# Another order of the work between the attention pipeline and the expert pass, on one NeuronCore

**Trace summary.** How to read it: one execution, slowest core, us unless ns; L and a number is a source line. 1 busy time by engine, 2 the same in 40 slices (tenths; PEclk the granted TensorE clock), 3 DMA queues, 4 the chain that set the end, 5 groups by cost and what they waited for, 6 DMA issues and landing times.

```text
span 1773.1 us, 38933 instructions
## 1 busy us (share of the span) xinstructions
PE 1603.7 (90%) x10530; PEld 1255.1 (71%) x10531; DVE 1430.1 (81%) x2915; ACT 1168.8 (66%) x1947; POOL 964.7 (54%) x844
## 2 busy tenths in 40 slices
PE   3789999999999999999998638999999999999997
PEld 3457767767676767777776527888888888888886
DVE  3678999999999999999999775676667666766665
ACT  2467887888887878787877744555555555555554
POOL 3475878787878777777776441332333233323323
PEclk8799999999999999999999868999999999999999
DMA  5455453535353535444445142333333333333332
GB/s 166 118 147 131 130 148 107 147 105 146 106 144 108 143 109 139 113 138 114 134 112 193 38 176 54 55 52 52 55 53 54 52 55 52 54 52 55 52 52 33
DMA packets 144483, 174.80 MB, mean 99 GB/s; under 512 B 18096, under 2 KB 128944, under 8 KB 139440
## 3 DMA queue, kind: packets, MB, share of 16 engines
q1 hardware_dynamic: 118128, 137.94, 28.2%
q0 software_dynamic: 25728, 35.67, 11.5%
q10 hardware_dynamic: 576, 0.56, 0.1%
HBM read 102.98 MB, written 70.59 MB: 98 GB/s over the span
## 4 chain that ended last, share of the span: by engine, by line
PE 55%; DVE 21%; issue 9%; ACT 4%; DMA 1%; DVEq 1%; POOL 0%; POOLq 0%; ACTq 0%; SPq 0%
PE ps_st L1683 12%; PE ps_st L1708 11%; PE ps_job L1718 7%; DVE mx L1058 6%; PE ps_job L1450 5%; PE ps_job L1722 4%; PE ps_job L1478 3%; PE ps_sm L1699 3%; PE ps_job L1537 3%; DVE mid_mem L1028 3%; PE ps_sm L1515 2%; DVE mid_mem L1183 2%; PE ps_st L1496 2%; PE ps_sm L1692 2%; DVE stage_mem L1028 2%
## 5 line engine op out<-in xcount | busy, mean ns | idle before, releaser
L745 POOL DMA_INDIRECT out_rows<-ysb,xb x136 | 212.0, 1559 | 499.8 <-DVE ysb L1395 465.1
L1058 DVE TENSOR_REDUCE mx<-ps_sm 128x2 f32<-128x512 f32 x512 | 335.8, 683 | 30.2 <-PE ps_sm L1515 29.6
L997 ACT CAST wd_parts<-wd_all 128x1024 fp32r x136 | 142.8, 1050 | 290.2 <-PE ps_job L1722 290.0
L1028 DVE TENSOR_TENSOR wd_parts<-wd_all,wd_parts 128x1024 fp32r<-128x1024 f32 x136 | 166.7, 1226 | 204.8 <-ACT wd_parts L997 204.5
L785 ACT ACTIVATE att_mem<-ps_st 128x1024 f32<-128x1024 f32 x256 | 264.4, 1035 | 3.3 <-PE ps_st L1496 2.3
L1683 PE MATMUL ps_st<-wg_high,xb_T 128*128 x544 | 206.1, 419 | 9.7 <-issue 7.6
L1708 PE MATMUL ps_st<-wu_high,xb_T 128*128 x544 | 204.6, 417 | 0.0
L1515 PE MATMUL ps_sm<-scores_mem 96*128 96x256 bf16 x1024 | 185.5, 277 | 13.5 <-DVE mx L1058 7.1
L1450 PE MATMUL ps_job<-mid_mem 128*128 128x256 f32 x736 | 177.1, 383 | 0.0
L628 POOL TENSOR_TENSOR mid_mem<-stage_mem 128x512 f32<-128x512 f32 x64 | 86.6, 1353 | 164.0 <-ACT stage_mem L772 163.7
L704 POOL DMA_INDIRECT sorted_rows<-hrow,slots x128 | 129.1, 1009 | 82.6 <-DVE slots L1248 42.8
(11 more groups left out here) (206 smaller groups left out, 3833.3 us busy)
## 6 DMA issues: line engine op xcount, KB each, us to landing
scores_mem<-k_parts SPq DMA_DIRECT2D x384, 64.0 KB, 2.4
xb<-sorted_rows SPq DMA_DIRECT2D x136, 136.0 KB, 2.1
k_parts<-stage_mem SPq DMA_DIRECT2D x32, 384.0 KB
q_parts<-stage_mem SPq DMA_DIRECT2D x32, 384.0 KB
scores_mem<-q_parts SPq DMA_DIRECT2D x32, 384.0 KB, 5.0
stage_mem<-in_xT SPq DMA_DIRECT2D x32, 256.0 KB, 2.8
scores_mem<-q_parts SPq DMA_DIRECT2D x32, 256.0 KB, 5.5
mid_mem<-in_xT SPq DMA_DIRECT2D x32, 256.0 KB, 2.7
```

The costliest lines, as they stand in the source:

```text
L745: pool.indirect_dma_start(out=out, out_offset=bass.IndirectOffsetOnAxis(ap=xb[:, n.par, ROW_ID:ROW_ID + 1].bitcast(U32), axis=0), in_=ysb[ ...
L997: act.copy(wd_parts[:, :, 0], wd_all[:, bass.ds(column, 2 * FF)].rearrange("p (k d) -> p k d", k=4)).then_inc(f_wh.sem, 1)
L1028: return v.tensor_tensor(o, a, b, op)
L1058: v.tensor_reduce(mx[:, :, h], ps_sm[h % 2][:], AX.X, ALU.max).then_inc(v_max.sem, 1)
```

**Starting point.**

| | before |
|---|---|
| device time, median of three | 1776.75 us |
| profiled execution, its own device time | 1774.88 us |
| span of the profiled execution | 1773.1 us |
| PE busy, share of the span | 1603.7 us, 90% |
| DVE busy | 1430.1 us, 81% |
| ACT busy | 1168.8 us, 66% |
| POOL busy | 964.7 us, 54% |

**Task.**

```python
x = x + attention(cond(x, cond_1024))            # 16 heads of 16, rotary q, k, v; outputs rotated back, then Wo
# recurrence over the 256 tokens of a batch, by feature
f = sigmoid(x @ W_f.T + b_f); i = sigmoid(x @ W_i.T + b_i)
s = f + i + EPS; f = f / s; i = i / s
info = i * (x @ W_h.T + b_h)
lc = cumsum(log(f + EPS)); padded = [0, lc]
hidden = cumsum(exp(lc[-1] - padded[:-1]) * info) + exp(lc) * cond_1024
# experts: the two largest logits of 8 choose experts and weights
logits = hidden @ gate_w
for e in range(8):
    out += combine[:, e] * ((silu(hidden @ gate_proj[e]) * (hidden @ up_proj[e])) @ down_proj[e])
x = x + out
```

**Patch.** It reorders the drain on four engines. The output rotation of the last batch (`last_rope_outputs`) and the normalising of its two gates (`last_normal_gates`) run on VectorE and not on GpSimd, and the logarithm of its forget gate waits for the forget gate alone, through a new semaphore. `gate_low(2)`, `gate_low(3)` and `up_low(0)` come after the block tables, `up_low(1)` and `up_low(2)` after the first block's transposed rows; the other pieces move inside the drain. On ScalarE the high parts are placed otherwise, and `retention` and `decays` of the last batch go ahead of `shares(last(1))`. The load of the fourth part of the down weights is issued ahead of the pad stores and waits for `v_new`, `a_ln` and the last store of `x1`.

```diff
@@ -412,6 +412,7 @@
         ps_y = ps_job
         tables_ready, pads_in, tail_zeroed = sem("tables_ready"), sem("pads_in"), sem("tail_zeroed")
         ends_ready = sem("ends_ready")
+        last_forget = sem("last_forget")
         f_w, f_wrow = sem("f_w"), event("f_wrow")
         pads_made = sem("pads_made")
         xb_in, added = transfer("xb_in", 1, XBUF), transfer("added", 1, XBUF)
@@ -587,15 +588,14 @@
 
             all_steps(sp, step_and_weights)
 
-
+            sp.wait_ge(v_new.sem, v_new.of(last(0)))
+            sp.wait_ge(a_ln.sem, a_ln.of(last(0)))
+            sp.wait_ge(x1_stored.sems[last(0).par], x1_stored.of(last(0)))
+            load_experts(wd_all, w_down, PARTS - 1, down_w_in)
             sp.wait_ge(ends_ready, 1)
             for e in range(PAD_HALF):
                 row = sp.value_load(at_i[0:1, e:e + 1], min_val=0, max_val=SORTED - P)
                 sp.dma_start(sorted_rows[bass.ds(row, P), :], pad_rows[:]).then_inc(pads_in, 16)
-            sp.wait_ge(pe["lg"].sem, pe["lg"].of(Batch(None, NB - 1)))
-            sp.wait_ge(pe["hid"].sem, pe["hid"].of(Batch(None, NB - 1)))
-            sp.wait_ge(x1_stored.sems[Batch(None, NB - 1).par], x1_stored.of(Batch(None, NB - 1)))
-            load_experts(wd_all, w_down, PARTS - 1, down_w_in)
             sp.wait_ge(pads_in, 16 * NE)
             sp.wait_ge(tail_zeroed, 32)
             sp.wait_ge(tables_ready, 1)
@@ -721,10 +721,8 @@
 
             def drain():
                 normal_gates(last(1))
-                rope_outputs(last(0))
                 scatter(last(3))
                 scatter(last(2))
-                normal_gates(last(0))
                 scatter(last(1))
                 scatter(last(0))
 
@@ -864,7 +862,10 @@
             def retention(d):
                 if d.there:
 
-                    act.wait_ge(g_gate.sem, g_gate.of(d))
+                    if d.i is None and d.offset == NB - 1:
+                        act.wait_ge(last_forget, 1)
+                    else:
+                        act.wait_ge(g_gate.sem, g_gate.of(d))
 
                     if d.has(1):
                         act.wait_ge(v_cum.sem, v_cum.of(d.back(1)))
@@ -954,27 +955,27 @@
                 admit(last(1))
                 forget(last(1))
                 exp(last(0), 7)
+                outputs(last(0), 3)
                 gate_high(0)
-                outputs(last(0), 3)
                 gate_high(1)
-                gate_high(2)
                 residual_rows(last(1))
                 retention(last(1))
                 hidden_rows(last(2))
-                gate_high(3)
                 turned_outputs(last(0))
+                gate_high(2)
                 decays(last(1))
                 shares(last(2))
+                gate_high(3)
                 up_high(0)
                 admit(last(0))
                 forget(last(0))
                 hidden_rows(last(1))
                 residual_rows(last(0))
                 up_high(1)
+                retention(last(0))
+                decays(last(0))
                 shares(last(1))
-                retention(last(0))
                 up_high(2)
-                decays(last(0))
                 up_high(3)
                 shares(last(0))
                 hidden_rows(last(0))
@@ -1290,6 +1291,27 @@
 
             all_steps(v, step, [(steps, V_STEPS * UNROLL)], DRAIN)
 
+            def last_rope_outputs():
+                c = last(0)
+                v.wait_ge(v_tr.sem, v_tr.of(c))
+                v.wait_ge(g_v.sem, g_v.of(c))
+                v.wait_ge(g_o.sem, g_o.of(c.back(1)))
+                flat = o_norm[:].rearrange("p c f -> p (c f)")
+                tt(t1[:], flat, ro[:, 0], ALU.mult).then_inc(v_steps, 1)
+                tt(t2[:], flat, ro[:, 1], ALU.mult).then_inc(v_steps, 1)
+                v.wait_ge(v_steps, steps.up(2))
+                v.wait_ge(pe["aro"].sem, pe["aro"].of(c.back(1)))
+                to = o_rope[:].rearrange("p c (h a i) -> p (c h) a i", h=NH, a=2)
+                t1v, t2v = (t[:].rearrange("p (g i a) -> p g i a", i=HALF, a=2) for t in (t1, t2))
+                tt(to[:, :, 0], t1v[:, :, :, 0], t1v[:, :, :, 1], ALU.add).then_inc(v_steps, 1)
+                v.wait_ge(v_steps, steps.up(1))
+                tt(to[:, :, 1], t2v[:, :, :, 0], t2v[:, :, :, 1], ALU.add).then_inc(g_o.sem, 1)
+
+            def last_normal_gates():
+                v.wait_ge(v_rc.sem, v_rc.of(last(0)))
+                tt(fg[:], fg[:], rc[:], ALU.mult).then_inc(last_forget, 1)
+                tt(ig[:], ig[:], rc[:], ALU.mult).then_inc(g_gate.sem, 1)
+
             def drain():
                 scaled_info(last(2))
                 cumulate_info(last(2))
@@ -1298,36 +1320,35 @@
                 reciprocal(last(1), 0)
                 reciprocal(last(1), 1)
                 take_ranks(last(3))
-                gate_low(0)
+                places(last(3))
                 normalise(last(0), 0)
                 normalise(last(0), 1)
-                gate_low(1)
+                last_rope_outputs()
+                take_logits(last(2))
                 new_info(last(1))
-                places(last(3))
-                take_logits(last(2))
+                top_two(last(2))
                 cumulate(last(1))
-                gate_low(2)
-                top_two(last(2))
-                gate_low(3)
+                gate_low(0)
                 residual(last(0))
                 scaled_info(last(1))
                 cumulate_info(last(1))
                 add_decayed(last(1))
                 take_ranks(last(2))
                 places(last(2))
+                gate_low(1)
                 gate_sum(last(0))
                 reciprocal(last(0), 0)
                 reciprocal(last(0), 1)
+                last_normal_gates()
+                cumulate(last(0))
+                new_info(last(0))
                 take_logits(last(1))
                 top_two(last(1))
-                take_ranks(last(1))
-                new_info(last(0))
-                places(last(1))
-                cumulate(last(0))
                 scaled_info(last(0))
                 cumulate_info(last(0))
                 add_decayed(last(0))
-                up_low(0)
+                take_ranks(last(1))
+                places(last(1))
                 take_logits(last(0))
                 top_two(last(0))
                 take_ranks(last(0))
@@ -1382,8 +1403,9 @@
             v.tensor_scalar(exp_tab[:], ps_job[0][:, NBLK:2 * NBLK], float(NE - 1), float(2 * FF), ALU.min, ALU.mult
             ).then_inc(tables_ready, 1)
             v.tensor_copy(blk_e[:], ps_job[0][:, NBLK:2 * NBLK]).then_inc(tables_ready, 1)
-            up_low(1)
-            up_low(2)
+            gate_low(2)
+            gate_low(3)
+            up_low(0)
             def ffn(n_x, n_g, n_d, n_y):
                 if n_d.there:
                     column = v.value_load(exp_tab[0:1, bass.ds(n_d.index, 1)], min_val=0, max_val=(NE - 1) * 2 * FF)
@@ -1399,6 +1421,8 @@
                     high, low = (xb_T[:, n_x.par % 2, part].rearrange("p c t -> p (c t)") for part in range(2))
                     tt(low, ps_tx[:, 0:2 * P], high.bitcast(F32), ALU.subtract).then_inc(f_xT.sem, 1)
                     if n_x.i is None and n_x.offset == 0:
+                        up_low(1)
+                        up_low(2)
                         up_low(3)
                 if n_d.there:
                     v.wait_ge(f_guT.sem, f_guT.of(n_d))
```

**Effect.** About level: a run takes 0.37% less time than it did.

The changed kernel took 1769.89 us (median of five executions, 1768.49 to 1773.02) where the kernel before took 1776.75 us (now also five, 1775.16 to 1779.83): ratio 0.9963, 95% interval 0.9950 to 0.9975. That is 6.9 us less. The forecast was 1771.0 us.

What follows compares the result with a forecast made beforehand. No engine is full between loop and expert pass; a chain of single operations sets the time. Terms -6.3 (last scatter's start), -3.8 (landing) and +4.7 us (stall, clock) sum to -5.4 us; predicted 1771.0 us, range 1765.5 to 1776.0 us.

Steps and rivals of the forecast that it cites:

- its sum, 5.4 us gained: Whole kernel: -6.3 us at the last scatter's start, -3.8 us at its landing, +4.7 us coming back: -5.4 us.
- Both halves: Drain and expert-pass start: first rows ready about 10 us earlier; 4.7 us comes back before and during the up matmuls.
- The residual 5 us earlier: Drain, last batch: rotation near 2.6 us on VectorE, outputs copied before weight casts, subtraction gone; residual ends about 5 us earlier.
- Another 2.5 us from the gates on VectorE and the logarithm ahead of the other batch's shares: Drain, last batch's gates: these add about 2.5 us, so its slots come some 7.5 us earlier.
- The last scatter's start only 6.3 us earlier: GpSimd, end of drain: the scatters before the last group come no earlier, so 6.3 us is counted, not 7.5.
- Landing after 4 us and not 7.8: Last scatter, issue to landing: with the last megabyte of down weights loaded early, 4 us for 7.82: 3.8 us more gained.
- the way to a slower kernel, about 1779 us: Drain: VectorE subtractions slow GpSimd's scatters, landing does not shorten, rotation gains only 2 us; with the stall, about 1779 us.
- 3.7 us of stall ahead of the first up matmuls and 1 us of slower clock: Expert-pass start: three subtractions, 6.8 us less about 3 us of gate matmuls, stall TensorE; a later clock rise may cost 1 us.

**Why the prediction was right, and where its terms were off.**

The forecast was 1771.0 us (its sum, 5.4 us gained, gives 1771.4); 1769.89 us was measured, 6.9 us gained, 0.37% with an interval of 0.25 to 0.50%. The main cause is a shorter chain: no engine is full in the drain, and from the last batches' gates to the first sorted row the chain of single operations became 10.6 us shorter (the first row's transposes begin 54.28 us after the gate sum of the last-but-one batch, an operation that no kernel here moves, and not 64.87). Of that 4.3 us came back at the start of the expert pass, 3.6 us of them because subtractions that had stood in the drain were moved to where TensorE waits for them. Both halves were foreseen. What is left at the first output matmul is 6.25 us in the traces; from the gate sum to the end of the span it is 6.73 us. All distances below are counted from that gate sum.

- *The residual 5 us earlier, by a rotation of 2.6 us on VectorE in place of 5.8 us on GpSimd and one subtraction fewer ahead of it.* It ended 4.85 us earlier, the rotation took 2.2 us. The engine is the smaller part of this: with the rotation alone put back on GpSimd it took 4.2 us, not 5.8, and the residual ended only 1.9 us later. The rest goes with the order of the work. In the kernel before, the rotation's first product on GpSimd took 3.26 us beside a subtraction, against 1.27 us with the rotation alone put back, and the residual stood about 1 us behind another subtraction. With the weight splits put back between these operations the residual ended 6.1 us later although the rotation stayed on VectorE.
- *Another 2.5 us from the gates on VectorE and the logarithm ahead of the other batch's shares.* The last batch's slots came 7.67 us earlier, 2.8 us more than the residual. With the two gate products alone back on GpSimd the logarithm ended 2.2 us later: it then waits for two products of 1.26 us, and on VectorE for one of 0.7 us. The new place of the logarithm was not undone alone. In the kernel before, it began 0.44 us after the second product had ended, behind the other batch's shares and a table load; with the products alone back on GpSimd, 0.03 us after. So its place is worth about 0.4 us, an estimate.
- *The last scatter's start only 6.3 us earlier, because GpSimd issues the last-but-one batch's four scatters no earlier.* It began 6.9 us earlier, 0.8 us less than the slots gained. Those four did bind: all eight ran in one row, with 0.30 us between. But they began 0.7 us earlier (37.65 us and not 38.37), which the forecast left out.
- *Landing after 4 us and not 7.8, because the last megabyte of down weights is out of the way.* The number came true, 4.30 us, and that is partly luck: the reason is only partly the one given, and a cost that the sum left out came with it. With that load alone put late again the landing took 6.38 us, so the load is worth 2.1 us and not 3.8. Of the other 1.4 us, 0.55 go with the load's issue, 0.30 us behind the last scatter's start in the kernel before and 0.25 us ahead of it in this one, and 0.9 with a load that landed more slowly before; why it did stays open. The cost left out: a subtraction that ran as the last scatter started stretched it from 0.97 to 2.84 us. With the subtractions made to wait for that scatter, the first row's transposes came 1.1 us earlier. The forecast had named subtractions that slow GpSimd's scatters as the way to a slower kernel, about 1779 us; they act, but take back 1.1 us and not the whole gain.
- *3.7 us of stall ahead of the first up matmuls and 1 us of slower clock.* The stall was 3.6 us: with two of the three late subtractions replaced by copies on ScalarE, which was idle, it went. The stretch from the first up matmul to the first output matmul was then 0.7 us shorter, 6.35 us and not 7.09, but no run shows that the stall causes this. Two kernels with the same stall (the one with the late load and the one whose subtractions wait for the last scatter) needed 6.44 and 6.47 us, and the one with the splits put back, which has no stall, 4.95 us, since TensorE's clock had risen already at the first up matmul. So the moment of the rise moves from one execution to another by more than the 1 us forecast.

Below, the stretches of the changed kernel (us; busy time of PE, PEld, DVE, ACT, POOL; then the granted clock). TensorE works at 0.50, its level of 1.2 GHz, through the gate matmuls, stands almost idle for 4 us, and then does the up matmuls of the first block at 0.50 and part of the next at a mean of 0.67. Here it is at 0.67 from 2.8 to 5.8 us after its first up matmul. Without the stall it was at 0.91 from 2.6 to 5.6 us, but with the same stall, in the kernel whose subtractions wait for the last scatter, it was at 0.89 from 2.8 to 5.8 us.

```profile
1062.00:1065.00 3.00, 2.43 (x6) 1.95 (x7) 3.00 (x3) 1.11 (x1) 0.00 (x0) 0.50 0.50 134
1065.00:1069.00 4.00, 0.92 (x4) 0.32 (x2) 4.00 (x3) 1.91 (x3) 0.00 (x0) 0.50 0.35 104
1069.00:1072.00 3.00, 2.83 (x7) 2.28 (x8) 0.27 (x1) 0.00 (x0) 0.00 (x0) 0.50 0.00 0
1072.00:1075.00 3.00, 3.00 (x14) 2.45 (x13) 1.92 (x2) 0.58 (x2) 0.00 (x0) 0.67 0.00 0
```

The parts do not add up to the whole: undoing the splits' move, the gates, the late load and the rotation one at a time costs 3.9, 2.15, 1.9 and 1.8 us at the first output matmul, 9.8 us together against a gain of 6.25. One reason is that they share the same waits. Another is that the undoing of the splits' move also set one subtraction ahead of the last-but-one batch's ranks, where the kernel before had none, and so began the last batch's scatters 2.0 us later than their slots asked for. Less that, the splits' move is worth about 1.9 us, an estimate, and no part is clearly the largest.

The clock tells only the kernel with the splits put back from the changed one (ratio 1.0005, 0.9991 to 1.0020, against 0.9963); the other parts were read from the traces, and their times lie in overlapping intervals. Clock and traces do not agree in full. Against the kernel before, the changed kernel gained 6.6 us by its ratio and 6.7 us by its trace, but each of the six variants gained 1.7 to 5.0 us less by its ratio than by its trace. With one trace for each kernel, and the start of the drain moving by 4.9 us among them, what makes this difference stays open; part of the 6.9 us may be luck of the five executions.

**What to carry to other kernels.**

In a serial tail, look at each engine's queue as one list: a step moved to a faster engine can still stand behind filler work on that engine, so see to the filler too, and filler comes back as a stall where its result is first needed. Price it there: the filler that you send, less the time in which TensorE has other work before the first use (here 6.8 less 3 us). Before moving work to cover a transfer, see which instructions start while it runs: here a 2.28 us two-input VectorE operation that was running when GpSimd started a scatter delayed that scatter by 1.9 us. And when an experiment puts work back, check that it lands where it was: one subtraction in a new place cost about 2 us here.

**What the runs showed of the hardware.**

GpSimd and VectorE held each other up, and which started first mattered. A scatter that started while a 2.28 us subtraction with both inputs in SBUF ran took 2.84 us in the changed kernel, against 0.97 us alone. In the kernels with the late load, with the splits put back and with two late subtractions replaced it was 2.83 us, with the gate products on GpSimd 2.71 us, and with the rotation there 2.54 us. In the changed kernel that scatter ended at 1055.80 us, about 0.9 us after the first subtraction (half of the 4.48 us of the pair from 1052.67). In the kernel before, the last scatter began first, 0.53 us ahead of the subtraction, and took 0.97 us.

```profile
1056.32 0.97 POOL L704 DMA_INDIRECT sorted_rows<-hrow,slots  x1 [0.30 <-issue]
1056.85 4.48 DVE L1028 TENSOR_TENSOR wu_low<-stage_mem,wu_high 128x2048 fp32r<-128x2048 f32 x2
```

GpSimd's product of 128x512 took 3.26 us where a subtraction ran beside it and 1.27 us where none did. The other way round, a product that began 0.05 us ahead of a subtraction took 1.27 us, and the subtraction 3.36 us in place of 2.28. These are rows of the kernel before.

```profile
1007.05 1.27 POOL L661 TENSOR_TENSOR mid_mem<-mid_mem 128x512 f32<-128x512 f32 x1 [11.80 <-DVE mid_mem L1099]
1007.10 3.36 DVE L1028 TENSOR_TENSOR wg_low<-gate_mem,wg_high 128x2048 fp32r<-128x2048 f32 x1
```

The Trainium skill, "SBUF — State Buffer", section "Who interferes with whom", says that a VectorE instruction with two inputs in SBUF contends with a GpSimd instruction that reads SBUF, and that the order of issue decides which one blocks. By that rule the held scatters and products are what should happen, and these traces agree, with 2.84 against 0.97 us for a held scatter, 3.26 against 1.27 us for a held product, and 3.36 against 2.28 us for a held subtraction. The same section infers that such a two-input operation leaves the writing of DMA descriptors alone; here an indirect DMA issued from GpSimd was held by one for 1.9 us, and the measurement decides, for this form of DMA.
